# Grouped cross attention: another order of the pieces in a period, and later places for exponentials and finished rows

## What was changed

The list of pieces is reordered, so that each step has at most one small piece early and one or two large ones around it; the shared banks then alternate strictly. ScalarE does the exponentials of step n behind the eviction of T (at the end of the step if there is no T), except in steps 1 and 5, where they stay first. The reciprocals of the sums move to the start of the next step. GpSimd's roots and context splits move to other steps. The final normalisation of rows, and the store of a finished block, move one period later. The weights are loaded and split in another order (k, first q group, v, second q group, o).

```diff
@@ -1750,10 +1750,10 @@
         step = []
         if own:
             step.append(("S", "own", n))
-        early = {0: [("v", "own")], 1: [("yA0", "prev")], 2: [("xT0", "next"), ("kT1", "own")], 3: [("xT1", "next"), ("qT1_1", "own")],
-                 4: [("q0_0", "next")], 5: [("q0_1", "next")], 6: [("kT0", "next")], 7: [("qT0_1", "next")]}
-        late = {0: [("q1_0", "own")], 1: [("q1_1", "own")], 2: [("qT1_0", "own"), ("yA1", "prev")], 3: [("k", "next")],
-                4: [("yB0", "prev")], 5: [], 6: [("qT0_0", "next"), ("yB1", "prev")], 7: []}
+        early = {0: [("kT1", "own")], 1: [("v", "own")], 2: [("xT0", "next")], 3: [("qT1_0", "own")], 4: [("qT1_1", "own")],
+                 5: [("q0_0", "next")], 6: [("kT0", "next")], 7: [("qT0_0", "next")]}
+        late = {0: [("q1_0", "own")], 1: [("q1_1", "own")], 2: [("yA0", "prev")], 3: [("yA1", "prev"), ("xT1", "next")],
+                4: [("k", "next")], 5: [("yB0", "prev")], 6: [("q0_1", "next")], 7: [("yB1", "prev"), ("qT0_1", "next")]}
         step += [(what, whose, None) for what, whose in early[n]]
         step.append(("T", "own", n - T_LAG) if n >= T_LAG else ("T", "prev", n + HH - T_LAG))
         step += [(what, whose, None) for what, whose in late[n]]
@@ -1767,8 +1767,8 @@
 
 
 
-    banks = {"v": 0, "q1_0": 1, "yA0": 0, "q1_1": 1, "xT0": 0, "kT1": 1, "qT1_0": 0, "yA1": 1, "xT1": 0, "qT1_1": 1, "k": 0,
-             "q0_0": 1, "yB0": 0, "q0_1": 1, "kT0": 0, "qT0_0": 1, "yB1": 0, "qT0_1": 1}
+    banks = {"kT1": 0, "q1_0": 1, "v": 0, "q1_1": 1, "xT0": 0, "yA0": 1, "qT1_0": 0, "yA1": 1, "xT1": 0, "qT1_1": 1, "k": 0,
+             "q0_0": 1, "yB0": 0, "kT0": 1, "q0_1": 0, "qT0_0": 1, "yB1": 0, "qT0_1": 1}
     rings = {"S": 2, "T": 4, "O": 6}
     of = {"prev": 1 - u, "own": u, "next": 1 - u}
     out = []
@@ -1898,10 +1898,11 @@
         out_ready = sem("out_ready")
         STEPS = 6
 
-        LOADS_AT = {(-1, 0): [4, 5], (0, 0): [6, 7], (0, 1): [8, 9], (6, 0): [10, 11], (6, 1): [12], (7, 1): [13, 14, 15, 16, 17],
+        LOADS_AT = {(-1, 0): [4, 5], (0, 0): [6, 7], (0, 1): [8, 9], (6, 0): [10, 11], (6, 1): [12], (7, 0): [13, 14], (7, 1): [15, 16, 17],
                     (8, 1): [18, 19]}
-        SPLITS_AT = {(-1, 7): [4, 5], (0, 1): [6], (0, 3): [7], (0, 5): [8], (0, 7): [9], (6, 4): [10], (7, 1): [11], (7, 2): [12],
-                     (7, 3): [13], (7, 4): [14], (7, 6): [15], (8, 4): [16], (8, 5): [17], (8, 7): [18], (9, 0): [19]}
+        SPLITS_AT = {(-1, 7): [4, 5], (0, 1): [6], (0, 3): [7], (0, 5): [8], (0, 7): [9], (6, 5): [10], (6, 7): [11], (7, 0): [12],
+                     (7, 2): [13], (7, 3): [14], (7, 5): [15], (8, 5): [16], (8, 6): [17], (9, 1): [18], (9, 3): [19]}
+        EARLY_EXPS = (1, 5)
 
         def placed(table, w, n):
             return table.get((w, n), []) if isinstance(w, int) else []
...
@@ -1935,15 +1940,28 @@
                 half, kind, slot = k // PIECES, k % PIECES, k % 2
                 if k >= 2:
                     sp.wait_ge(w_split, k - 1)
-                if kind < 2:
-                    src = weights["kv"[kind]].rearrange("(c p) n -> p c n", p=P)[:, :, half * GH * HD:(half + 1) * GH * HD]
+                if kind in (0, 3):
+                    src = weights["kv"[kind // 3]].rearrange("(c p) n -> p c n", p=P)[:, :, half * GH * HD:(half + 1) * GH * HD]
                 elif kind < 6:
-                    g, c = half * GH + (kind - 2) // 2, (kind - 2) % 2
+                    g, c = half * GH + kind // 4, (kind - 1) % 4 if kind < 3 else kind - 4
                     src = weights["q"].rearrange("(c p) n -> p c n", p=P)[:, 2 * c:2 * c + 2, g * 512:(g + 1) * 512]
                 else:
                     h = half * HH + 2 * (kind - 6)
                     src = weights["o"].rearrange("(c p) n -> p c n", p=P)[:, h:h + 2, :]
                 sp.dma_start(raw[:, slot, :].rearrange("p (c n) -> p c n", c=src.shape[1]), src).then_inc(raw_loaded[slot], 16)
+
+            def store(x_now, back, u):
+
+                w = x_now.w - back
+                in_first_half = isinstance(w, int) and w < B or x_now.half == 0
+                if in_first_half:
+                    b = w
+                    sp.wait_ge(z_added, w + 1)
+                else:
+                    b = x_now.b - back
+                    sp.wait_ge(out_ready, (b + 1) * 2)
+                dst = half_way if in_first_half else x_dst
+                sp.dma_start(dst[b].rearrange("(j p) d -> p j d", p=P), z[:, u]).then_inc(stored[u], 16)
 
             def period(x_now, prev, own, following):
                 w, u = x_now.w, x_now.u
@@ -1964,24 +1982,15 @@
                     load_context(after)
                 for k in placed(LOADS_AT, w, 1):
                     load_piece(k)
+                if at is None or at >= 2:
+                    store(x_now, 2, u)
                 if own:
                     if at is None or at >= 2:
                         sp.wait_ge(stored[u], x_now.pair * 16)
                     src = x_src if x_now.half == 0 else half_way
                     sp.dma_start(z[:, u], src[x_now.b].rearrange("(j p) d -> p j d", p=P)).then_inc(z_loaded[u], 16)
-                if prev:
-                    if at is not None and at == B:
-                        b, half = B - 1, 0
-                    else:
-                        b, half = x_now.b - 1, x_now.half
-                    if half == 0:
-                        sp.wait_ge(z_added, w)
-                        dst = half_way
-                    else:
-                        sp.wait_ge(out_ready, (b + 1) * 2)
-                        dst = x_dst
-                    sp.dma_start(dst[b].rearrange("(j p) d -> p j d", p=P), z[:, 1 - u]).then_inc(stored[1 - u], 16)
                 if at == UNITS_IN_ALL:
+                    store(x_now, 1, 1 - u)
                     for k in range(2):
                         sp.wait_ge(stored[k], 16 * UNITS_IN_ALL // 2)
 
@@ -2001,6 +2010,11 @@
                 pool.wait_ge(context_rounded, w * KC + (c + 1))
                 subtract(pool, ctx_parts[1][:, c, :], context[:, c, :], ctx_parts[0][:, c, :]).then_inc(context_split, 1)
 
+            def row_root(nth):
+
+                pool.wait_ge(moved, nth * STEPS)
+                pool.tensor_tensor(rstd[:, :], vareps[:, :], core.minus_half[:, 0:TT], ALU.pow).then_inc(rstd_ready, 1)
+
             def normalise(w, s):
 
                 pool.wait_ge(inverse_ready, w * HH + (s + 1))
@@ -2010,26 +2024,27 @@
             def period(x_now, prev, own, following):
                 w = x_now.w
                 for n in range(HH):
-                    if n == 1 and following:
+                    if n == 2 and own:
+                        root(w * 3 + 3, 2)
+                    if n == 5 and following:
+                        root(w * 3 + 4, 0)
+                    if n == 7 and following:
+                        root(w * 3 + 5, 1)
+                    if n == 2 and following:
                         pool.wait_ge(context_loaded, (w + 2) * 16)
                         if own:
                             pool.wait_ge(v_split, w + 1)
-                    if n == 6 and following:
-                        root(w * 3 + 5, 1)
                     if n == 0 and prev:
                         normalise(w - 1, HH - 1)
                     if n > 0 and own:
                         normalise(w, n - 1)
-                    if n == 1 and following:
+                    if n == 0 and rows_of_last_but_one(x_now):
+                        row_root(x_now.b - 1)
+                    if n == 2 and following:
                         for c in range(KC):
                             split_context(w + 1, c)
-                    if n == 2 and own:
-                        root(w * 3 + 3, 2)
-                    if n == 4 and following:
-                        root(w * 3 + 4, 0)
-                    if n == 7 and prev and (x_now.half == 1 and not (isinstance(w, int) and w == B)):
-                        pool.wait_ge(moved, x_now.b * STEPS)
-                        pool.tensor_tensor(rstd[:, :], vareps[:, :], core.minus_half[:, 0:TT], ALU.pow).then_inc(rstd_ready, 1)
+                if isinstance(w, int) and w == UNITS_IN_ALL:
+                    row_root(B)
 
             every_unit(pool, period)
 
@@ -2076,15 +2091,21 @@
                     for k in range(4):
                         round_piece(k)
                 for n, step in enumerate(grouped_schedule(prev, own, following)):
+                    left = own
                     for what, whose, h in step:
                         of = u if whose == "own" else 1 - u
                         of_w = {"prev": w - 1, "own": w, "next": w + 1}[whose]
                         if what == "S":
-                            exps(h)
+                            if n in EARLY_EXPS:
+                                exps(n)
+                                left = False
                         elif what == "T":
                             wait_full(f"T{h}", of)
```

(43 more changed lines are left out.)

## The computation

```python
q = (hidden_states @ Wq).reshape(B, S, N_HEADS, HEAD_DIM)
k = (encoder_hidden_states @ Wk).reshape(B, S_enc, N_KV_HEADS, HEAD_DIM)
v = (encoder_hidden_states @ Wv).reshape(B, S_enc, N_KV_HEADS, HEAD_DIM)
q = rms_norm(q, q_norm_w)
k = rms_norm(k, k_norm_w)
k = jnp.repeat(k, groups, axis=2)
v = jnp.repeat(v, groups, axis=2)
scores = jnp.einsum('bqhd,bkhd->bhqk', q, k) * scale
probs = jax.nn.softmax(scores, axis=-1)
out = jnp.einsum('bhqk,bkhd->bqhd', probs, v)
out = out.reshape(B, S, N_HEADS * HEAD_DIM)
return out @ Wo
...
x = _layernorm(x + _L1_xattn_ref(x, ctx_2048, ...), axis=-1)
```

## Where the time went without the edit

| what | value |
|---|---|
| time, median of 3 runs | 3999.43 us (3989.26 to 4010.76) |
| time of the profiled execution | 4002.97 us |
| its span | 4000.7 us |
| TensorE matmul busy | 3229.5 us, 81% |
| VectorE busy | 1840.8 us, 46% |
| ScalarE busy | 1259.5 us, 31% |
| GpSimd busy | 455.2 us, 11% |
| granted TensorE clock, mean | 0.913 |

### One profiled run, no edit

How to read it: one execution, slowest core, us unless ns; L and a number is a source line. 1 busy time by engine, 2 the same in 40 slices (tenths; PEclk the granted TensorE clock), 3 DMA queues, 4 the chain that set the end, 5 groups by cost and what they waited for, 6 DMA issues and landing times. The chain is left out here.

```text
span 4000.7 us, 48773 instructions
## 1 busy us (share of the span) xinstructions
PE 3229.5 (81%) x16434; PEld 2107.9 (53%) x16467; DVE 1840.8 (46%) x3379; ACT 1259.5 (31%) x3220; POOL 455.2 (11%) x469
## 2 busy tenths in 40 slices
PE   6999568877875799999688857888788888699894
PEld 5666322222221578678455536777677777444442
DVE  5666556666664221121266645554555555211113
ACT  2333234444443011111244334444444443111110
POOL 1000100000001100000000013222233221400002
PEclk9999778898987899999899979999888989899997
DMA  1000254444342100000100021011110100610223
GB/s 64 21 21 16 66 80 69 68 68 68 68 72 72 53 22 11 11 22 6 40 22 21 21 64 53 28 42 45 61 48 27 37 32 17 249 58 32 98 80 123
DMA packets 128285, 207.67 MB, mean 52 GB/s; under 512 B 9720, under 2 KB 60376, under 8 KB 128128
## 3 DMA queue, kind: packets, MB, share of 16 engines
q1 hardware_dynamic: 111424, 166.86, 16.2%
q0 software_dynamic: 7664, 27.40, 2.0%
q10 hardware_dynamic: 9040, 11.33, 0.9%
HBM read 146.87 MB, written 58.29 MB: 51 GB/s over the span
## 5 line engine op out<-in xcount | busy, mean ns | idle before, releaser
L1148 DVE TENSOR_REDUCE x_minus_max<-banks 128x2 f32<-128x1024 f32 x256 | 309.1, 1222 | 175.8 <-PE banks L1256 173.0
L1093 ACT ACTIVATE x_probs<-banks 128x512 f32<-128x512 f32 x512 | 290.9, 596 | 289.2 <-PE banks L1274 216.6
L1274 PE MATMUL banks<-x_stacked_q,x_stacked_k 105*128 105x512 bf16 x512 | 210.2, 422 | 78.5 <-ACT x_probs L1093 57.6
L481 ACT ACTIVATE a_probs<-banks,a_minus_max 128x128 f32<-128x128 f32 (+1 forms) x512 | 209.0, 425 | 146.8 <-DVE a_minus_max L564 144.9
L1256 PE MATMUL banks<-x_stacked_k,x_stacked_q 102*128 102x512 bf16 x512 | 174.4, 427 | 88.3 <-DMA x_stacked_k<-x_mask_parts_dram 63.6
L2070 ACT ACTIVATE x_probs<-banks,x_minus_max,x_rroot 128x256 f32<-128x256 f32 x256 | 142.3, 560 | 274.7 <-DVE x_minus_max L2173 274.7
L2007 POOL TENSOR_TENSOR x_probs<-x_probs,x_inverse 128x512 f32<-128x512 f32 x128 | 141.9, 1109 | 663.0 <-DVE x_inverse L2272 663.0
L1274 PEld LDWEIGHTS banks<-x_stacked_q,x_stacked_k 105*128 105x128 bf16 x512 | 50.8, 100 | 297.7 <-ACT x_probs L1093 187.1
L105 PE MATMUL banks<-x_w_o_high,x_ctxT_high 128*128 128x512 f32 x256 | 127.4, 498 | 68.4 <-DVE x_kT_rest L2259 60.6
L2724 DVE TENSOR_TENSOR m_h<-banks,m_silu 128x512 f32<-128x512 f32 x39 | 27.0, 691 | 319.1 <-PE banks L2840 165.5
L564 DVE TENSOR_REDUCE a_minus_max<-banks 128x2 f32<-128x512 f32 (+1 forms) x192 | 131.7, 686 | 83.8 <-remote 57.3
(11 more groups left out here) (377 smaller groups left out, 7892.0 us busy)
## 6 DMA issues: line engine op xcount, KB each, us to landing
x_x<-x_after SPq DMA_DIRECT2D x24, 512.0 KB, 4.1
x_parts_dram<-x_parts SPq DMA_DIRECT2D x16, 768.0 KB, 8.7
x_stacked_q<-x_parts_dram SPq DMA_DIRECT2D x48, 256.0 KB
x_stacked_k<-x_parts_dram SPq DMA_DIRECT2D x48, 256.0 KB
x_after<-a_z SPq DMA_DIRECT2D x16, 512.0 KB, 2.8
x_after<-x_z SPq DMA_DIRECT2D x16, 512.0 KB, 2.9
x_context<-in_ctxT SPq DMA_DIRECT2D x16, 512.0 KB, 5.0
m_w<-in_m_g SPq DMA_DIRECT2D x8, 1024.0 KB, 5.5
```

Of the source, the lines that this page charges most:

```text
L481: ins = act.activation(probs[:, n % 3, i * width:(i + 1) * width], psum[uses.bank(use)][:, i * width:(i + 1) * width], ACT.Exp, bias=minus ...
L1093: act.activation(probs[:, n % 8, :], psum[at.bank(f"exp{n}")], ACT.Exp, scale=SCALE)\
L1148: dve.tensor_reduce(minus_max[:, c % 2, h % 4, 2 * (n % 2):2 * (n % 2) + 2], at.pair(use), AX.X, ALU.max, negate=True)\
L1274: ins = pe.matmul(psum[at.bank(use)], stacked[1][u][:, h, s * P:(s + 1) * P], stacked[0][u][:, h, :], start=True, stop=True)
```

## Timing with the edit

Faster: a run takes 6.1% less time than it did.

The changed kernel takes 3756.42 us (median of 4 runs, 3753.86 to 3762.4) against 4002.39 us of the kernel before, measured beside it. The ratio is 0.939, with a 95% interval of 0.9361 to 0.9419. The profiled execution took 3762.4 us, with a span of 3760.6 us against 4000.7 us.

A forecast was written before the change was run, and what follows sets the result against it. The prediction took TensorE, waiting for shared banks, to bound the stage. Shorter waits (118 us) plus regained clock (31 us) less new waits (31 us) gave 118 us off 3999 us, so 3880 us, range 3815 to 3960 us.

The forecast's parts named there:

- TensorE bounds the stage, and it waits for evictions in banks 0 and 1: Grouped cross attention: TensorE busy 50.6 of 60 us, waiting almost only for shared banks VectorE has not freed, 9.4 us a period.
- Both parts of the change shorten these waits: Large products between small pieces of one bank; evictions no longer behind maximum and exponentials, except steps 1 and 5.
- 80% of 9.4 us of waits a period would go: TensorE's waits behind kT1, xT0 and xT1: 7.5 us a period gone, 118 us in all.
- Under half of the clock's cost would come back: Slow matmuls behind stalls cost about 4.8 us in 60; shorter stalls return 2 us a period, 31 us.
- New tight places: kT0 waiting for scaled k rows, qT0_0 directly after the second q product, reciprocals after later exponentials: 2 us a period, 31 us lost.
- The later normalisation and stores are off the path: Final row normalisation and block stores, moved later, were claimed to be off the path; no size given.
- The sum: Whole kernel: 118 + 31 - 31 = 118 us saved, so 3999 - 118 = 3881, rounded to 3880 us.
- The way to the other side: Three new waits of about 4 us a period replace 9.4 us, clock falls as before: about 4040 us; chance of slower 0.07.

## Looking back

### Why the prediction was right in direction and wrong in size

The main cause of the measured 245 us: TensorE no longer stops three times a period (one sequence and one half of the heads; the stage has 16) for a shared PSUM bank, and so no longer falls to half clock behind these stops. In the stage its idle time fell from 199.6 to 49.7 us (150 us), and the time that it needs for the same 4800 matmuls from 839.4 to 750.4 us (89 us).

- **TensorE bounds the stage, and it waits for evictions in banks 0 and 1: right.** The period went from 61.2 to 47.0 us when those waits went, with no work removed.
- **Both parts of the change shorten these waits: right.** With the new order alone the kernel took 3809.8 us, with the deferred exponentials alone 3830.1 us, with both 3756.4 us, from 4002 us. Banks 0 and 1 took turns in the old list as well; what is new is what stands between two pieces of one bank. For kT1, xT0 and kT0 it is now a product of 2.8 us of TensorE time, so the eviction has that long; for xT1 it is the values product and the scores, beside the small pieces that stood there before. The deferral takes maximum and exponentials out of the way of the eviction. Each alone leaves only short pauses, so their gains overlap.
- **80% of 9.4 us of waits a period would go, 7.5 us: too small.** These were the waits behind the transposes kT1, xT0 and xT1, in a steady period 3.83 + 3.15 + 2.73 = 9.7 us. All of it went: none of the three occurs in a steady period after.
- **Under half of the clock's cost would come back, 2 us a period or 31 us: the step that failed most.** The estimate of that cost was near the mark (it said 4.8 us in 60; the runs give 5.4 us a period, which is 61.2 less 9.7 of pauses and 46.1 of work at full clock, so an estimate too), but all of it came back in the steady part. The clock there is 1.00, and over the stage TensorE's busy time fell by 89 us. I treated the slow stretches as if some were bound to stay. With the deferred exponentials alone, 4.4 us of pauses a period were left, and the clock was already 0.97 over the stage, with TensorE busy for 768.3 us; with the order alone it was 0.97 and 770.5 us. One added pause of 2.6 to 3.6 us in each period of the new kernel brought slow stretches back behind 12 of the 16 pauses, and the kernel took 80.5 us more, 5.0 us a period.
- **New tight places would cost 2 us a period: too large.** Of the three that the prediction named, one appeared: kT0 waits 0.9 to 1.1 us a period for the scaled k rows. TensorE's waits behind transposes of q come to 1.6 + 1.4 us in 15 periods, and it has no wait for the normalised probabilities, which need the reciprocals.
- **The later normalisation and stores are off the path: not contradicted, and not tried alone.** The first half of the heads has no such normalisation, and there the new order, with the stores moved but without the deferral, already brought the period from 61.2 to 47.8 us. In the second half the kernel before had a further wait behind v of about 1.2 us a period. It is gone in the kernel after, but also with the deferred exponentials alone, where normalisation and stores keep their old places; a period of the second half took 51.2 to 51.3 us there, as one of the first half did.
- **The sum.** In the prediction's terms a period gives 9.7 + 5.4 - 0.9 = 14.2 us, not 7.5 + 2 - 2 = 7.5 us. In 15.7 periods that is 223 us. The rest lies in the periods that were longer than 61.2 us: before, the one that takes in the second weights lasted 74.4 us (2806.78 to 2881.16), and those of the second half 61 to 65 us, against 47.0 to 47.9 us after.
- **The way to the other side, new stalls larger than the old ones, was not met.** Even with three pauses added to each period, of 1.8 to 3.9 us, the new kernel took 3915.9 us.

In a steady period before, the granted clock was 0.50 for a while behind each of the three pauses, of 2.7 to 3.8 us, and 1.00 elsewhere; after, it is 1.00 throughout a steady period. The Trainium skill, "TensorE: Matmul & The Clock Gate", in "A second HAM failure mode: psum-queue depth-cycling", tells of a kernel that cycles through PSUM banks and whose short idle times between groups of matmuls made the clock swing between its two levels. The trace of the kernel before agrees, with 0.50 and 1.00 by turns.

Before, the eviction of kT1 on ScalarE began at 2621.14 us, directly behind the exponentials of its step, though its transposes had begun at 2617.09 us and took 0.38 us. The timeline of the kernel before:

```profile
2617.09 0.38 PE L2376 MATMUL banks<-ident,x_k_rows 128*128 128x128 f32 x2
...
2620.60 0.55 ACT L2070 ACTIVATE x_probs<-banks,x_minus_max,x_rroot 128x256 f32<-128x256 f32 x1
...
2621.14 0.47 ACT L2119 ACTIVATE x_kT_high<-banks,x_gain 128x256 fp32r<-128x256 f32 x1
```

The same page of the Trainium skill, in "Architectural detail: the array is 16× 32×32, not 1× 128×128", calls ScalarE and VectorE strict first-in, first-out. The trace agrees: the eviction began 3.7 us after its transposes had ended, right behind the exponentials of its step.

### What to carry to other kernels

Where TensorE waits for evictions, look for two costs of each pause: its idle time, and what TensorE does at half clock behind it. Take both from the rows, as not every pause has the second. Then look at the two ends of the wait: put work of another bank, longer than an eviction, between two pieces of the same bank, and take everything that itself waits (a maximum, an exponential) out of the evicting engine's way. Here either of the two made the pauses short, and most of the clock came back at once: TensorE's busy time in the stage fell from 839.4 us to 770.5 us with the order alone and to 768.3 us with the deferral alone, and only to 750.4 us with both. So their gains don't add.

### What the runs showed of the hardware that was not expected

Pauses of the same length do not always cost the same. With one wait added to each period of the new kernel, behind the scores of step 5, the same pause of 2.96 us was followed by a stretch at 1.2 GHz in one period (2629 to 2638 us) and by none in another (2940 to 2951 us). With three waits added to each period (steps 2, 5 and 7), no pause of the steady part of the first half of the heads (2465 to 2800 us) was followed by one, as these windows show for a pause of step 5:

```profile
2580.00:2584.00 4.00, 4.00 (x37) 4.00 (x36) 2.34 (x5) 2.92 (x8) 1.04 (x1) 1.00 0.86 261
2584.00:2588.00 4.00, 0.94 (x7) 0.72 (x6) 1.84 (x6) 1.75 (x6) 2.01 (x2) 1.00 0.37 139
2588.00:2592.00 4.00, 4.00 (x21) 3.27 (x20) 0.69 (x1) 1.36 (x3) 0.00 (x0) 1.00 0.35 129
```

And in the second half of that kernel even a pause of 1.83 us, some 8 us behind one of 1.10 us, was followed by a slow stretch:

```profile
2997.00:3001.00 4.00, 3.17 (x24) 2.77 (x22) 2.35 (x7) 2.58 (x6) 1.45 (x1) 1.00 0.00 0
3001.00:3006.00 5.00, 4.00 (x11) 3.13 (x12) 0.89 (x2) 0.95 (x4) 1.19 (x2) 0.66 0.00 2
```

So neither the sum of the pauses nor the longest of them gives the cost of the clock by itself, nor does the place of a pause in the period. What decides it was not settled here; pauses of 0.9 to 1.1 us, the only regular ones in the kernel after, cost none.
